# A mixer and mixture-of-experts block on one core: the first stage reordered on all engines, the last stage gated on VectorE

## The diff under test

In the first stage VectorE takes xT's low half from GpSimd. The row x1 is not added to the beta row on GpSimd and stored: the beta row is copied into the output by DMA early in the step, and x1 is then added to it by an accumulating DMA. The load of the next x is issued ahead of the loads of xr and ga_row. The two router weights are computed as (1 + tanh(d/2))/2 rather than sigmoid(d). The out projection's four tiles go to the banks 5, 0, 1 and 5 rather than all to bank 5. The order of calls changes on TensorE, ScalarE and VectorE. In the last stage all eight blocks are multiplied by `fin_g` on VectorE, of which GpSimd did four before, and epsilon goes into ScalarE's square root as its bias.

```diff
@@ -257,9 +256,18 @@
...
+        def block_rows(t, b):
+            return t[b * SEQ:(b + 1) * SEQ, :] if isinstance(b, int) else t[bass.ds(b * SEQ, SEQ), :]
+
+        def beta_row(b):
+            src = modd[b:b + 1, 3:4, :] if isinstance(b, int) else modd[bass.ds(b, 1), 3:4, :]
+            return src.rearrange("a r d -> a (r d)").partition_broadcast(SEQ)
+
         def col(t, b):
...
             return t[:, b:b + 1] if isinstance(b, int) else t[:, bass.ds(b, 1)]
+
+        OUT_BANK = (5, 0, 1, 5)
...
         def three(pe, ps, stat, mov, first, last, lo_first=False):
...
             def body(i, front, mid, route, pre):
+                if front:
+                    sp.dma_start(block_rows(out_rows, i), beta_row(i)).then_inc(S["beta_stored"], 16)
+                if pre and not (isinstance(i, int) and i == 0):
+                    sp.wait_ge(S["xn_done"], i + 1)
+                    sp.dma_start(xa[:, :, :], rows_of(x_rows, i + 1)).then_inc(S["xa_loaded"], 16)
                 if mid:
...
                     sp.dma_start(ga_row[:, :], mod_bc(i - 1, 0, 1)).then_inc(S["ga_loaded"], 16)
-                if pre and not (isinstance(i, int) and i == 0):
-                    sp.wait_ge(S["xn_done"], i + 1)
-                    sp.dma_start(xa[:, :, :], rows_of(x_rows, i + 1)).then_inc(S["xa_loaded"], 16)
                 if route:
...
                     sp.dma_start(rows_of(moe_acc, b), rows[:, :, 0:D]).then_inc(S["row_stored"], 16)
-                    sp.wait_ge(S["x1p_done"], b * SUB + SUB)
-                    sp.dma_start(rows_of(out_rows, b), x1p[:, :, :]).then_inc(S["row_stored"], 16)
                     if not (isinstance(b, int) and b == NB - 1):
                         sp.dma_start(rt_row[:, :, :].rearrange("p r d -> p (r d)"),
-                                     mod_bc(b + 1, 1, 4)).then_inc(S["rt_loaded"], 16)
+                                     mod_bc(b + 1, 1, 3)).then_inc(S["rt_loaded"], 16)
                 if isinstance(i, int) and i == 2:
...
@@ -462,7 +464,7 @@
...
                         pool.wait_ge(S["xn2_done"], b * SUB)
-                        pool.wait_ge(S["x1p_done"], b * SUB)
+                        wait_alone(pool, S["x1_stored"], b * 16)
                 pool.tensor_tensor(tmp[:, j, :], tmp[:, j, :], ga_row[:, :], ALU.mult).then_inc(S["x1_step"], 1)
...
...
-                pool.tensor_scalar(rows[:, :, C_W], weights[:, k, :], 1 / WS, None, ALU.mult)\
+                pool.tensor_scalar(rows[:, :, C_W], weights[:, k, :], 0.5 / WS, 0.5 / WS, ALU.mult, ALU.add)\
                     .then_inc(S["payload"], 1)
...
             def scatter(b, k, rows):
...
@@ -511,10 +513,15 @@
             def body(i, front, mid, route, pre):
...
                     b = i - 2
+
+                    wait_alone(pool, S["x1_done"], (b + 1) * SUB)
+                    wait_alone(pool, S["beta_stored"], (b + 1) * 16)
+                    pool.dma_start(rows_of(out_rows, b), x1[:, :, :], accum_op=ALU.add)\
+                        .then_inc(S["x1_stored"], 16)
                     pool.wait_ge(S["rt_loaded"], (b + 1) * 16)
...
@@ -525,16 +532,11 @@
...
                             .then_inc(S["row_done"], 1)
-                    for j in range(SUB):
-                        pool.tensor_tensor(x1p[:, j, :], x1[:, j, :], rt_row[:, 2, :], ALU.add)\
-                            .then_inc(S["x1p_done"], 1)
                 if mid:
...
                     route_first(i - 2)
-                if pre:
-                    xT_lo(i + 1)
                 if mid:
...
@@ -543,7 +545,6 @@
...
-            xT_lo(0)
             pool.wait_ge(S["b2_loaded"], 16)
...
@@ -588,18 +589,13 @@
...
             pool.wait_ge(S["fin_g_loaded"], 16)
+            wait_alone(pool, S["x1_stored"], 16 * NB)
             def add_out(b):
...
             for b in range(NB):
-                if b in GATED_BY_POOL:
-                    pool.wait_ge(S["fin_norm"], b + 1)
-                    pool.tensor_tensor(fin_v[b], fin_v[b], fin_g[:, b:b + 1, :].to_broadcast([P, SUB, D]),
-                                       ALU.mult).then_inc(S["fin_mul_pool"], 1)
-                    pool.wait_ge(S["fin_mul_pool"], GATED_BY_POOL.index(b) + 1)
...
@@ -678,17 +674,14 @@
...
                     gate(i, 0)
+                    h_hi(i, 2)
                 if mid:
                     hnT_hi(i - 1, 0)
-                    hnT_hi(i - 1, 1)
-                if front:
-                    h_hi(i, 2)
-                if mid:
-                    hnT_hi(i - 1, 2)
                 if front:
...
                 if mid:
-                    hnT_hi(i - 1, 3)
+                    for j in range(1, SUB):
+                        hnT_hi(i - 1, j)
                 if route:
...
@@ -699,6 +692,10 @@
...
                             .then_inc(S["xn2_done"], 1)
+                if isinstance(i, int) and i == 0:
+                    mixer_weights_hi()
+                if front:
+                    gate(i, 1)
                 if mid:
...
@@ -709,10 +706,10 @@
...
                         act.activation(sT[:, 0, m, :], s_f[:, m, :], ACT.Copy).then_inc(S["s_hi"], 1)
-                if isinstance(i, int) and i == 0:
-                    mixer_weights_hi()
-                if front:
-                    gate(i, 1)
+                if front:
+                    gate(i, 2)
+                if pre:
+                    xn_norm(i + 1)
                 if route:
...
@@ -720,14 +717,12 @@
...
                     act.wait_ge(S["scattered"], (NB - 1) * (32 * SUB))
-                    act.wait_ge(S["row_stored"], (NB - 1) * 32)
+                    act.wait_ge(S["row_stored"], (NB - 1) * 16)
                     act.activation(h2x[:, :, 0:D], h2x_last[:, :, 0:D], ACT.Copy).then_inc(S["payload_copy"], 1)
+                if front:
+                    gate(i, 3)
                 if pre:
-                    xn_norm(i + 1)
-                if front:
-                    gate(i, 2)
-                if front:
-                    gate(i, 3)
+                    xT_split(i + 1)
                 if route:
...
@@ -735,10 +730,8 @@
...
                         act.wait_ge(S["payload"], b * 5)
-                    act.activation(weights[:, 0, :], dlt[:, :], ACT.Sigmoid, scale=-1.0)
-                    act.activation(weights[:, 1, :], dlt[:, :], ACT.Sigmoid).then_inc(S["weights_done"], 1)
-                if pre:
-                    xT_split(i + 1)
+                    act.activation(weights[:, 0, :], dlt[:, :], ACT.Tanh, scale=-0.5)
+                    act.activation(weights[:, 1, :], dlt[:, :], ACT.Tanh, scale=0.5).then_inc(S["weights_done"], 1)
                 if front:
...
@@ -804,8 +797,8 @@
...
             for b in range(NB):
-                act.wait_ge(S["fin_var"], b + 1)
-                act.activation(fin_std[:, b, :], fin_mv[:, b, :, 1], ACT.Sqrt).then_inc(S["fin_sqrt"], 1)
+                act.wait_ge(S["fin_step"], (b + 1) * (2 * SUB))
+                act.activation(fin_std[:, b, :], fin_mv[:, b, :, 1], ACT.Sqrt, bias=eps_col[:, :]).then_inc(S["fin_sqrt"], 1)
                 if b >= 1:
...
@@ -878,6 +871,12 @@
...
+            def xT_lo(b):
+                for k in range(KD):
+                    dve.wait_ge(S["xT_hi"], b * KD + k + 1)
+                    dve.tensor_tensor(xT[:, 1, k, :], xT_f[:, k, :], xT[:, 0, k, :], ALU.subtract)\
+                        .then_inc(S["xT_lo"], 1)
+
             def h_lo(b, m):
...
@@ -927,10 +926,10 @@
...
                 dve.scalar_tensor_tensor(out=tmp[:, j, :], in0=colsum[:, :], scalar=m16[:, j:j + 1],
-                                         in1=bank[5][:, D:2 * D], op0=ALU.mult, op1=ALU.add)\
+                                         in1=bank[OUT_BANK[j]][:, D:2 * D], op0=ALU.mult, op1=ALU.add)\
                     .then_inc(S["o_step"], 1)
                 dve.wait_ge(S["o_step"], b * (2 + SUB) + 3 + j)
-                dve.scalar_tensor_tensor(out=tmp[:, j, :], in0=bank[5][:, 0:D], scalar=std[:, j:j + 1],
+                dve.scalar_tensor_tensor(out=tmp[:, j, :], in0=bank[OUT_BANK[j]][:, 0:D], scalar=std[:, j:j + 1],
                                          in1=tmp[:, j, :], op0=ALU.mult, op1=ALU.add).then_inc(S["t_done"], 1)
...
@@ -1066,19 +1065,17 @@
...
                     h_lo(i, 1)
-                if mid:
-                    hnT_lo(i - 1, 0)
-                    hnT_lo(i - 1, 1)
                 if pre:
...
                 if mid:
-                    hnT_lo(i - 1, 2)
+                    hnT_lo(i - 1, 0)
                 if front:
...
                 if mid:
-                    hnT_lo(i - 1, 3)
+                    for j in range(1, SUB):
+                        hnT_lo(i - 1, j)
                 if route:
...
@@ -1105,6 +1102,8 @@
...
                     slots(i - 2)
+                if pre:
+                    xT_lo(i + 1)
                 if front:
...
@@ -1225,9 +1226,6 @@
...
                     dve.bn_aggr(fin_mv[:, b, j, :], fin_st[:, b, j, :]).then_inc(S["fin_step"], 1)
```

(52 more changed lines are left out.)

## What the kernel has to compute

```python
h = layernorm(x) * (1 + ca) + sa
p = h @ in_proj_w.T
h, gate = p[..., :512], silu(p[..., 512:])
r = (grouped_conv1d(h, conv_w, taps=4, groups=8) + conv_b) * gate      # causal
hn = layernorm(r) * ln_g + ln_b
m = silu(hn @ fc_w.T + fc_b) @ cproj_w.T + cproj_b
x = x + ga * ((m + r) @ out_w.T)

h = layernorm(x) * (1 + cb) + sb
top_v, top_i = top_k(h @ Wr.T + br, 2)         # 8 experts
w = softmax(top_v)
t = sum(w[e] * (relu(h @ W1[e].T + b1[e]) @ W2[e].T + b2[e]) for e in top_i)
x = x + gb * (layernorm(h + t) * gamma + beta)
```

## Baseline

| what | value |
|---|---|
| time, median of 3 runs | 956.41 us (956.26 to 960.74) |
| time of the profiled execution, and its span | 957.88 us, 956.0 us |
| busy: TensorE, VectorE, ScalarE, GpSimd | 82%, 61%, 39%, 45% of the span |
| granted TensorE clock, mean | 0.927 |
| one step of the loop (from one DMA of x to the next, 269.25 to 319.59 us) | 50.3 us |
| remainder of a 128x512 tile on VectorE (line 889) | 0.68 us |
| the same work for xT on GpSimd (line 454), two tiles | 2.26 us |
| first of the last stage's work on VectorE, end of the span | 914.17 us, 956.0 us |

### One profiled run, no edit

One profiled execution on the slowest core, in us unless ns is written; L12 is line 12 of the kernel. 1 busy time (PEld: TensorE's weight loads), 2 busy tenths in 40 slices (PEclk: granted clock), 3 DMA queues, 4 the chain that ended last, 5 costly groups with the idle time before them and its releaser, 6 DMA issues.

```text
span 956.0 us, 19744 instructions
## 1 busy us (share of the span) xinstructions
PE 783.0 (82%) x6876; PEld 617.4 (65%) x6876; DVE 586.4 (61%) x1378; ACT 373.3 (39%) x712; POOL 428.5 (45%) x485
## 2 busy tenths in 40 slices
PE   5789897898989797956219998999999999999700
PEld 3556564565647474724208887999888998889700
DVE  6645556666665757564617686666775666756574
ACT  4242434435353445242105353333443333433342
POOL 2200246544545455565452534554444555444533
PEclk9999998999999999978559999999999999999955
DMA  7310132422222222225833345233453233232486
GB/s 228 112 35 1 50 103 97 156 63 72 83 72 77 78 66 68 62 73 191 318 78 110 57 124 140 44 50 49 122 141 56 44 50 50 46 50 50 81 242 116
DMA packets 76955, 88.65 MB, mean 93 GB/s; under 512 B 18328, under 2 KB 65704, under 8 KB 76784
## 3 DMA queue, kind: packets, MB, share of 16 engines
q1 hardware_dynamic: 52848, 50.87, 17.3%
q0 software_dynamic: 14880, 22.55, 13.5%
q10 hardware_dynamic: 9184, 14.68, 4.6%
HBM read 50.36 MB, written 37.72 MB: 92 GB/s over the span
## 4 chain that ended last, share of the span: by engine, by line
PE 62%; DVE 15%; DMA 6%; issue 5%; POOL 4%; ACT 3%; SPq 2%; DVEq 1%; ACTq 1%; POOLq 0%
PE bank L268 19%; PE bank L270 18%; PE bank L269 18%; DMA front_pool<-in_x 4%; DVE weight_pool L1059 2%; DVE newton_inner L835 2%; PE bank L1384 2%; POOL expert_lists L484 2%; PE bank L1519 1%; DMA weight_pool<-in_W2T 1%; PE bank L1374 1%; PE bank L1309 1%; DVE fin_st L1224 1%; SPq L327 1%; PE bank L1333 1%
## 5 line engine op out<-in xcount | busy, mean ns | idle before, releaser
L784 ACT ACTIVATE r_sb<-bank,b1c 128x256 f32<-128x256 f32 x288 | 119.4, 473 | 236.7 <-PE bank L270 232.3
L583 POOL DMA_INDIRECT moe_sum<-y_w,idcur x72 | 117.9, 1637 | 181.0 <-DVE y_w L1214 161.5
L1201 DVE CAST hnT<-r_sb 128x512 f16<-128x512 f32 x144 | 84.0, 583 | 60.4 <-ACT r_sb L784 55.0
L268 PE MATMUL bank<-xmT,weight_pool 128*128 128x256 f16 x400 | 109.8, 275 | 2.1 <-DVE xmT L1187 1.6
L269 PE MATMUL bank<-xmT,weight_pool 128*128 128x256 f16 x400 | 109.8, 274 | 0.0
L270 PE MATMUL bank<-xmT,weight_pool 128*128 128x256 f16 x400 | 109.8, 274 | 0.0
L268 PE MATMUL bank<-weight_pool,hnT 128*128 128x256 f16 x400 | 109.1, 273 | 0.5 <-DVE hnT L1203 0.5
L270 PE MATMUL bank<-weight_pool,hnT 128*128 128x256 f16 x400 | 109.0, 273 | 0.0
L269 PE MATMUL bank<-weight_pool,hnT 128*128 128x256 f16 x400 | 109.0, 273 | 0.0
L1203 DVE TENSOR_TENSOR hnT<-r_sb,hnT 128x512 f16<-128x512 f32 x144 | 103.3, 717 | 5.0
L268 PE MATMUL bank<-conv_w,hT 128*128 128x128 f16 x512 | 88.7, 220 | 7.0 <-DVE hT L883 7.0
(11 more groups left out here) (265 smaller groups left out, 2179.7 us busy)
## 6 DMA issues: line engine op xcount, KB each, us to landing
xm<-expert_lists SPq DMA_DIRECT2D x37, 256.0 KB, 3.0
front_pool<-in_x SPq DMA_DIRECT2D x16, 512.0 KB, 3.8
weight_pool<-in_W1T ACTq DMA_DIRECT2D x7, 1024.0 KB, 4.9
weight_pool<-in_W2T ACTq DMA_DIRECT2D x7, 1024.0 KB, 8.6
expert_lists<-filler SPq DMA_DIRECT2D x24, 264.0 KB, 2.9
out_x<-x1p SPq DMA_DIRECT2D x8, 512.0 KB, 3.4
moe_sum<-h2x SPq DMA_DIRECT2D x7, 512.0 KB, 2.9
rt_row<-modulation_rows SPq DMA_DIRECT2D x8, 384.0 KB, 4.4
```

Source lines behind the costliest of these rows:

```text
L268: pe.matmul(ps, sh, mh, start=first, stop=False)
L583: pool.indirect_dma_start(out=moe_acc, out_offset=bass.IndirectOffsetOnAxis(ap=idcur[:, j:j + 1], axis=0), in_=y_w[:, j, :], in_offset=Non ...
L784: act.activation(hf[:, c, :], bank[c // 2][:, (c % 2) * T:(c % 2 + 1) * T], ACT.Relu, bias=b1c[:, e * KF + c:e * KF + c + 1], scale=1 / WS)\
L1201: dve.tensor_copy(hm[:, 0, 2 * q:2 * q + 2, :], pair).then_inc(S["hm_hi"], 1)
```

## A guess before measuring

The prediction took a loop through TensorE, VectorE and ScalarE to bound the repeated stages, not TensorE's work alone. With 3.5 us off the last stage and 0 elsewhere, 956.4 us became about 953, range 940 to 963.

## Measured

The kernel now needs 0.56% more time.

The changed kernel takes 963.02 us (median of nine runs, 961.78 to 964.98), the kernel before 956.41 us beside it: a ratio of 1.0056, with an interval of 1.0039 to 1.0073. It is slower by 6.6 us. The profiled execution has a span of 960.8 us against 956.0.

What follows compares the result with a forecast made beforehand.

Steps and rivals of the forecast that it cites:

- no gain per stage: Repeated stages: 17.3, 8.6 and 24.5 us sum to 50.4 us against 50.3 before, so time per stage stays the same.
- conv 3's last matmul to the third projection: Seam between two repeated stages: this stretch was to lengthen to 17.3 us from 14.2.
- third projection to the fc products: Repeated stage, behind the seam: this stretch was to shorten to 8.6 us from 10.2.
- the rest: Remaining part of a repeated stage, outside the two stretches from conv 3's end to fc: 24.5 us instead of 25.9.
- The late ranks product: TensorE in the repeated stages: ranks following conv 3 and out tile 2 adds about 2.8 us on the loop.
- credits: Repeated stages: next x's 2.80 us wait removed, about 1.3 us of gate matmuls fill idle seam, Newton stall some 2 us shorter.
- xT on VectorE: Repeated stages: two xT subtractions before conv 3's result add about 1.4 us on VectorE to the loop.
- relief: Inner layer norm on VectorE: the Newton step's 2.97 us stall falls by some 2 us as GpSimd's xT subtraction leaves.
- The last stage: End of the kernel: fewer VectorE stalls, last gated block issued about 2.5 us earlier, output additions queue less; 3.5 us off.
- The way to the other side: VectorE's longer seam meets GpSimd's x1 additions, costing 1.5 us more in each of seven stages; about 963 us; slower 0.20.

## Looking back

### Why the prediction was wrong

The prediction was 953 us in a range of 940 to 963, with "faster" the likeliest outcome. The kernel took 963.02 us, just above the range and slower than the 956.41 us of before. The main cause of the slower time is the order that the change gives the ranks product on TensorE, which the routing of an earlier sequence needs: it stands behind the last convolution (conv 3) and an output tile, VectorE waits 4.4 to 4.55 us for it in each step of the loop and only then takes conv 3's result, and so everything behind it, the next step's third projection too, comes later. With ranks alone put back ahead of conv 3 the kernel took 941.5 us, 21.5 us less. A second cost stands beside it: where one step passes into the next (the seam), TensorE is now idle in one piece, 5.5 us long, and runs at half clock behind it. Filled with matmuls that nobody reads, the same kernel took 955.5 us. The prediction had the first cost in its sum and not the second.

**The step that failed: "no gain per stage", 50.4 against 50.3 us.** The prediction priced TensorE's work behind the seam at the clock that the trace of before showed, 1.00 from 165.4 us to the end of the loop. It worked out a longer seam and put the effect of its idle time on the clock at nothing, without a reason. Its sum against a step of the changed kernel and one of the kernel with 28 matmuls added in the idle time (measured from start to start, rounded; the third projection is a step's first matrix product that waits for hT's low half, which VectorE writes behind the inner layer norm; the fc products come after the first convolution):

| part of a step, us | predicted | changed | changed, added matmuls |
|---|---|---|---|
| conv 3's last matmul to the third projection | 17.3 | 16.4 | 16.5 |
| third projection to the fc products | 8.6 | 10.2 | 8.9 |
| the rest | 24.5 | 25.1 | 25.1 |
| sum | 50.4 | 51.7 | 50.4 |

The middle row, forecast at 8.6 us, is the term that was mis-sized. In the changed kernel the granted clock there is 0.50 at first, and matmuls of 128x512 start 0.43 us apart instead of 0.22. In the step ahead of this one and in the one behind it the half clock lasted longer, and the same row took 10.7 and 11.5 us; the two steps ahead took 53.3 and 52.2 us in all. With the idle time filled by matmuls that nobody reads, the clock stayed at 1.00 from the loop's second step to its end, a step took 50.4 us, and the kernel 955.5 us, inside the range: keeping the clock up gave 7.5 us net of the added work. Without that loss the time would have lain within the range, though still 2.5 us above the 953 forecast. The Trainium skill ("TensorE: Matmul & The Clock Gate", Part 1: The HAM clock gate) says that "the default state is throttled, and activity releases the throttle", with 1.2 and 2.4 GHz as the two levels. The trace agrees: the granted clock there is 0.50 at first and 1.00 later, and added activity alone kept it at 1.00.

The late ranks product alone does not explain the lower clock. With ranks moved ahead of conv 3, TensorE was still idle for 3.24 us in one piece and the clock still fell; adding 16 matmuls there took that kernel from 941.5 to 934.1 us, 7.4 us, and in the kernels with the added matmuls moving ranks was worth 21.4 us. The change also put the third projection ahead of the transposes that had split the idle time. No run put them back, so it is not shown that this order alone joins it.

**The late ranks product was seen, and its price was put against credits.** The prediction had TensorE's delay of 2.8 us and VectorE's slots (1.7 us) and xT (1.4 us) on the loop, and 17.3 us from conv 3 to the third projection; it was 16.4. VectorE's delay by ranks was 2.5 us, from conv 3's end at 312.7 us to 315.2. That it found no net loss came from what the change gives back in the same step, and these credits are real: with only the load of the next x issued earlier, the kernel before took 948.1 us instead of 956.7. So the zero was a balance of large terms: the order of ranks costs 21.5 us, the load alone gives 8.5. At full clock the balance held, 50.4 us a step as forecast, by some luck: the three terms came out at 16.5, 8.9 and 25.1 us instead of 17.3, 8.6 and 24.5, and the errors cancel.

**xT on VectorE.** It was priced at 1.4 us on the loop, with a relief of some 2 us for the layer norm's Newton step, a small iteration on VectorE. With xT's subtraction back on GpSimd, but placed early, the changed kernel took 958.0 us, 5.0 us less; from the rank addition to the third projection it took 11.6 us instead of 13.7, of which about 1.2 us are the subtraction itself. So the price was about right. The relief came too: the Newton operation that had taken 2.97 us while GpSimd worked on xT took 0.16 us. But it took 0.16 us as well with the subtraction early on GpSimd, so the relief came from its place and did not need VectorE.

**The last stage.** Forecast: 3.5 us less, with the last addition issued 2.5 us earlier. Measured: 5.2 us less, 3.0 us of it by the earlier issue and 2.2 us by less time from that issue to the end. Alone, on the kernel before, it gave 951.0 us against 957.7; in the profiled execution the stage was 5.7 us shorter. Direction and mechanism were right, the size was 1.7 us short. The Trainium skill ("GPSIMD Engine Reference", 1. Specifications) says that GpSimd's SBUF interfaces are shared with VectorE, with contention for VectorE instructions in a 2-port perf mode or with two SBUF inputs. In the trace of before, additions of 0.17 us on VectorE took up to 1.95 us while GpSimd multiplied a block, which fits the sharing; with no such product on GpSimd, none of VectorE's 128x4 operations in that stage takes as much as 0.5 us.

**The way to the other side** was named as 1.5 us more in each of seven stages by GpSimd's x1 additions, 963 us. That the time came out there is luck. The additions did stretch two small operations of the layer norm, by about 1 us a step (0.66 and 0.61 us, where their like take 0.16; 0.16 again where the additions came later). But that lies inside the 16.4 us measured from conv 3 to the third projection, less than the 17.3 forecast; what the sum lacked is the half clock behind it.

What stays open: with the 28 matmuls added the steps inside the loop are as long as before, yet the first stage is still 4.3 us longer (504.37 against 500.05 us). The starts of the third projection show where. In step 2 it comes at 111.9 us before, at 113.4 in the changed kernel and at 117.1 with the added matmuls, whose own work shows there. In the loop's second step it comes at 218.6, 223.4 and 225.9 us. From there to the first step behind the loop it takes 151.6, 157.3 and 151.3 us, and from there to the first expert product 129.9, 131.1 and 127.2 us. So the added matmuls themselves cost a part of the 4.3 us, and of the changed kernel's 11.7 us some 4.9 had come before the loop's second step, 5.7 in the loop and 1.2 behind it; no run took the 4.9 apart. Profiled executions of unchanged parts also differ: in the kernel with only the new last stage the first stage ended at 497.24 us, 2.8 us earlier than in the kernel before, so these splits are good to some 3 us.

### What to carry to other kernels

When a reordering makes TensorE's idle time longer or joins pieces of it into one, price the work behind it at both clock levels, even if the trace at hand shows the full clock everywhere. In an in-order queue, look at what stands behind a call that waits: here a small product that was needed only for routing held back the result that the next step's critical loop needed, and moving that one call was worth more (21.5 us) than all the rest of the change together, which took 956.4 us to 941.5. A forecast of "no change" that is a balance of two large terms should say what each is worth by itself, since one cheap run can separate them.

### What the runs showed of the hardware

- TensorE idle for 5.5 us in one piece, in steps 4 to 7 of the first stage, came back at a granted clock of 0.50, every time, for about 3 to 6 us. Idle times of 3.24 us (with ranks early) did so too, while the gaps of 1.66, 1.75 and 1.48 us in the kernel before left it at 1.00. Short gaps were not always safe: with only the load of the next x moved earlier, the clock fell to 0.50 at 206.6 us, just behind an idle time of 1.67 us, and the matmuls there started 0.43 us apart; the gaps of 1.65 and 1.64 us at the same place in the next two steps left it at 1.00. The fall need not come with the first matmul behind the gap: in step 0 of the kernel before a gap of 3.87 us was followed by a stretch at 1.00 (27 to 28 us) and one at 0.72 on average (28 to 30 us).
- Work that nobody reads made the kernel faster twice: 28 matmuls took 963.0 to 955.5 us, and 16 took 941.5 to 934.1 us.
- With the router weights computed by tanh instead of sigmoid, both table loads of 1.28 us that ScalarE made in each step of the loop are gone: the silu of the gates and tanh follow each other with no load between them.
